# First two token tiles normalised by GpSimd, x loaded ahead of the weights, and a new order of the first projections

## What was changed

GpSimd normalises tiles 0 and 1, and makes the low parts of the first two query pieces and of the rest of the first query chunk; VectorE did all of these. The load of tile 2 is issued second on SyncE's queue, ahead of the weights, and tile 3 alone on ScalarE's (they were one load there). TensorE runs 9 warming matmuls instead of 13, starts the key on the first sequence before it turns the second, and takes the matmuls on the low part of x (`project_rest`) later. ScalarE makes the first high x part ahead of its third weight piece instead of behind it, and makes the rest of the first query chunk after the first two swaps.

```diff
--- before.py
+++ after.py
@@ -63,14 +63,14 @@
 CHUNK_NO = {(w, i): n for n, (w, i, _) in enumerate(CHUNKS)}
 SLOTS = 3
 FIRST_CHUNKS = 5
-HIGH_ORDER = (1, 0, 2, 3, 4, 5, 6, 7, 8, 9) + tuple(range(10, len(CHUNKS)))
+HIGH_ORDER = (0, 1, 2, 3, 4, 5, 6, 7, 8, 9) + tuple(range(10, len(CHUNKS)))
 
 
 
 FIRST = ((2, 0, D), (1, 0, D), (1, D, 2 * D))
 FIRST_OF = {n: at for n, _, at in FIRST}
-WARM_FIRST, WARM_NEXT = 13, 1
-LOW_ON_DVE = (1, 0, 2, 3)
+WARM_FIRST, WARM_NEXT = 9, 1
+LOW_ON_DVE = (0, 2, 3)
 
 
 
@@ -192,10 +192,11 @@
 
 
         x_loaded = [sem(f"x_loaded{i}") for i in range(NSEQ)]
-        x0_loaded = [sem(f"x0_loaded{t}") for t in range(2)]
+        x0_loaded = [sem(f"x0_loaded{t}") for t in range(TT)]
         ident_loaded, tables_loaded = sem("ident_loaded"), sem("tables_loaded")
         first_loaded = [sem(f"first_loaded{i}") for i in range(len(FIRST))]
         first_hi, first_lo = sem("first_hi"), sem("first_lo")
+        first_lo_pool, xn_pool = sem("first_lo_pool"), sem("xn_pool")
         decay_loaded = [sem(f"decay_loaded{i}") for i in range(4)]
         had_loaded = sem("had_loaded")
         w_loaded = [sem(f"w_loaded{s}") for s in range(SLOTS)]
@@ -293,6 +294,7 @@
                 sp.dma_start(decay_sb[:, 4 * i:4 * i + 4, :], decay[i]).then_inc(decay_loaded[i], 16)
 
             sp.dma_start(x_sb[:, 0, :], x[0, :, 0, :]).then_inc(x0_loaded[0], 16)
+            sp.dma_start(x_sb[:, 2, :], x[1, :, 0, :]).then_inc(x0_loaded[2], 16)
             load_first(0)
             load_first(1)
             load_first(2)
@@ -305,7 +307,8 @@
             sp.dma_start(had_raw[:], hadamard).then_inc(had_loaded, 16)
             load_x(2)
             load_decay(1)
-            sp.wait_ge(first_lo, len(FIRST))
+            sp.wait_ge(first_lo, 1)
+            sp.wait_ge(first_lo_pool, len(FIRST) - 1)
             load_chunk(3)
             load_decay(0)
             load_chunk(4)
@@ -343,7 +346,7 @@
             def transpose_norm(dst, full, i, k):
                 for t in range(TT):
                     if i == 3:
-                        pe.wait_ge(xn_dve, TT + t + 1)
+                        pe.wait_ge(xn_dve, TT // 2 + t + 1)
                     else:
                         pe.wait_ge(xn_act, TT * (i - 1) + t + 1)
                     last = pe.transpose(dst[:, t * P:(t + 1) * P], xn[:, t, k * P:(k + 1) * P], ident_sb[:])
@@ -352,7 +355,7 @@
             def turn_first(b):
                 o = lin_bank(LIN_NO[("X", 0, b)])
                 for t in (2 * b, 2 * b + 1):
-                    pe.wait_ge(xn_dve, t + 1)
+                    pe.wait_ge(xn_dve if b else xn_pool, t % 2 + 1)
                     for k in range(KD):
                         at = k * SEQ + t % 2 * P
                         last = pe.transpose(o[:, at:at + P], xn[:, t, k * P:(k + 1) * P], ident_sb[:])
@@ -365,13 +368,20 @@
             def turn(i, k):
                 transpose_norm(lin_wait(("X", i, k)), lin_full, i, k)
 
+            def wait_low_first(kind, h):
+
+                if kind == "K":
+                    pe.wait_ge(first_lo, 1)
+                else:
+                    pe.wait_ge(first_lo_pool, 1 + h)
+
             def project(item):
 
                 kind, c, h = item
                 o = lin_wait(item)
                 chunk = ("wk", 0) if kind == "K" else ("wq", h // 4)
                 if h < 2 - (kind == "K"):
-                    pe.wait_ge(first_lo, 1 if kind == "K" else 2 + h)
+                    wait_low_first(kind, h)
                 else:
                     wait_low_weights(pe, CHUNK_NO[chunk])
                 at = (AT_K if kind == "K" else AT_Q) + h * KD * P
@@ -393,6 +403,12 @@
                     a = slice(at + k * P, at + (k + 1) * P)
                     pe.matmul(o[:, i], w_hi[:, a], xt_hi[:, k, i], start=k == 0, stop=False)
                     pe.matmul(o[:, i], w_lo[:, a], xt_hi[:, k, i], start=False, stop=False)
+
+            def project_rest(item, b):
+                kind, c, h = item
+                o = lin_bank(LIN_NO[item])
+                at = (AT_K if kind == "K" else AT_Q) + h * KD * P
+                i = slice(b * SEQ, (b + 1) * SEQ)
                 for k in range(KD):
                     pe.wait_ge(lin_free, LIN_NO[("X", 0, b)] + 1)
                     a = slice(at + k * P, at + (k + 1) * P)
@@ -529,12 +545,16 @@
             warm(WARM_FIRST)
             pe.wait_ge(ident_loaded, 16)
             turn_first(0)
+            warm(WARM_NEXT)
+            project_part(("K", 0, 0), 0)
             turn_first(1)
-            project_part(("K", 0, 0), 0)
+            project_part(("Q", 0, 0), 0)
+            project_rest(("K", 0, 0), 0)
             project_part(("K", 0, 0), 1)
-            project_part(("Q", 0, 0), 0)
+            project_rest(("Q", 0, 0), 0)
+            project_rest(("K", 0, 0), 1)
             project_part(("Q", 0, 0), 1)
-            warm(WARM_NEXT)
+            project_rest(("Q", 0, 0), 1)
             project(("Q", 0, 1))
             project_values(0, 0)
             project_values(0, 1)
@@ -735,17 +755,17 @@
                             swap(item)
 
             act.dma_start(x_sb[:, 1, :], x[0, :, 1, :]).then_inc(x0_loaded[1], 16)
-            act.dma_start(x_sb[:, 2:4, :], x[1]).then_inc(x_loaded[1], 16)
+            act.dma_start(x_sb[:, 3, :], x[1, :, 1, :]).then_inc(x0_loaded[3], 16)
             act.dma_start(ident_sb[:], ident).then_inc(ident_loaded, 16)
             high_first(0)
             high_first(1)
+            high_x_first(0)
             high_first(2)
-            high_x_first(0)
             high_x_first(1)
-            high_weights(1)
             high_weights(0)
             swap(("K", 0, 0))
             swap(("Q", 0, 0))
+            high_weights(1)
             high_weights(2)
             high_rope(("K", 0, 0))
             swap(("Q", 0, 1))
@@ -885,6 +905,19 @@
                 pool.wait_ge(rope_hi, r + 1)
                 pool.tensor_tensor(lo, qk[:, r % 2, :], hi.bitcast(F32), ALU.subtract).then_inc(rope_lo_pool, 1)
 
+            def low_first(i):
+                n, a, b = FIRST[i]
+                at = CHUNKS[n][2]
+                pool.wait_ge(first_hi, i + 1)
+                pool.tensor_tensor(w_lo[:, at + a:at + b], w_raw[:, n % SLOTS, a:b],
+                                  w_hi[:, at + a:at + b].bitcast(F32), ALU.subtract).then_inc(first_lo_pool, 1)
+
+            def norm_first(t):
+
+                pool.wait_ge(rstd_done, 1)
+                pool.tensor_scalar(xn[:, t, :], x_sb[:, t, :], mean_var[:, t, 0:1], rstd[:, t:t + 1],
+                                   ALU.subtract, ALU.mult).then_inc(xn_pool, 1)
+
             def low_weights(n):
                 _, _, at = CHUNKS[n]
                 a = FIRST_OF.get(n, 0)
@@ -914,7 +947,12 @@
             pool.memset(o_hi[:, 0, :, :].bitcast(F32), 0.0).then_inc(zeroed, 1)
             pool.wait_ge(half_set, 1)
             inverse_deviation(0, slice(0, 2))
+            norm_first(0)
+            norm_first(1)
             inverse_deviation(1, slice(2, TT))
+            low_first(1)
+            low_first(2)
+            low_weights(1)
             rope_add(("Q", 0, 0))
             rope_add(("Q", 0, 1))
             low_rope(("Q", 0, 0))
@@ -969,7 +1007,7 @@
                 half = i % HALVES
                 if i >= HALVES:
                     dve.wait_ge(x2_done, BH * half + t // 2 + 1)
-                elif i == 0 and t < 2:
+                elif i == 0:
                     dve.wait_ge(x0_loaded[t], 16)
                 else:
                     dve.wait_ge(x_loaded[BH * half + t // 2], 16)
@@ -1161,14 +1199,10 @@
             tile_mean(0, 2)
             tile_mean(0, 3)
             add_eps(0, slice(2, TT))
-            norm_apply(0, (0, 1))
             low_first(0)
             norm_apply(0, (2, 3))
             low_x_first(0)
-            low_first(1)
             low_x_first(1)
-            low_first(2)
-            low_weights(1)
             low_weights(0)
             dve.wait_ge(tables_loaded, 32)
             rotate(("K", 0, 0))
```

## The computation

```python
def reference(x, wq, wk, wv, wo, W1, W2, W3):
    x = x + attn(layernorm(x), wq, wk, wv, wo)
    return x + ffn(layernorm(x), W1, W2, W3)

# attn: 16 query heads, 4 key/value heads, 128 wide
q, k, v = x @ wq.T, x @ wk.T, x @ wv.T      # split into heads
q, k = rope(q), rope(k)                     # x * cos + rotate_half(x) * sin
# per head h: causal linear attention with decay lam_h = 2 ** (-8 (h + 1) / 16)
o[i] = sum over j <= i of exp(-lam_h * (i - j)) * (q[i] . k[j]) * v[j]
return o @ wo.T

# ffn: hidden 1024; fwht is the normalised Walsh-Hadamard transform
return fwht(silu(x @ W1.T) * (x @ W3.T)) @ W2.T
```

## Baseline

| | us |
|---|---|
| time, median of 3 runs (range) | 268.05 (267.92 to 268.21) |
| profiled execution, span | 265.9 |
| TensorE matmul busy | 260.6 (98%) |
| VectorE busy | 204.3 (77%) |
| ScalarE busy | 167.7 (63%) |
| GpSimd busy | 141.6 (53%) |
| share of the chain that ended last: TensorE, VectorE, issue, ScalarE | 87%, 9%, 2%, 1% |

### Its profile

How to read it: one execution, slowest core, us unless ns; L and a number is a source line. 1 busy time by engine, 2 the same in 40 slices (tenths; PEclk the granted TensorE clock), 3 DMA queues, 4 the chain that set the end, 5 groups by cost and what they waited for, 6 DMA issues and landing times.

```text
span 265.9 us, 4254 instructions
## 1 busy us (share of the span) xinstructions
PE 260.6 (98%) x1506; PEld 228.1 (86%) x1506; DVE 204.3 (77%) x339; ACT 167.7 (63%) x282; POOL 141.6 (53%) x102
## 2 busy tenths in 40 slices
PE   7998999999999999999999999999999999999995
PEld 6877788888989889788988889898898879988895
DVE  4999999999979898679899787995477984153333
ACT  3896997977897666655876868974362551043230
POOL 3067874878889366335687897899329100000000
PEclk9999999999999999999999999999999999999999
DMA  6952242032220000000020020200000001100002
GB/s 214 333 222 81 80 159 81 17 140 81 79 79 2 2 1 0 2 0 2 0 79 0 2 79 2 81 0 2 0 0 2 0 0 42 40 0 2 0 0 79
DMA packets 5779, 13.23 MB, mean 50 GB/s; under 512 B 640, under 2 KB 2816, under 8 KB 5760
## 3 DMA queue, kind: packets, MB, share of 16 engines
q1 hardware_dynamic: 5040, 12.26, 13.2%
q10 hardware_dynamic: 720, 0.72, 0.8%
HBM read 11.93 MB, written 1.05 MB: 49 GB/s over the span
## 4 chain that ended last, share of the span: by engine, by line
PE 87%; DVE 9%; issue 2%; ACT 1%; POOL 0%; DVEq 0%; POOLq 0%
PE bank L333 29%; PE bank L334 28%; PE bank L335 27%; PE bank L363 2%; PE bank L349 1%; DVE v_hid L1042 1%; DVE w_lo L1023 1%; DVE rope_b L1117 1%; DVE rope_a L1053 1%; DVE stats L978 1%; DVE rope_b L1061 1%; DVE x_sb L1141 1%; DVE xn L1009 1%; DVE xt_lo L1036 0%; DVE w_lo L1137 0%
## 5 line engine op out<-in xcount | busy, mean ns | idle before, releaser
L879 POOL TENSOR_TENSOR qk<-rope_a,rope_b 128x512 f32<-128x512 f32 x34 | 47.2, 1390 | 32.4 <-DVE rope_b L1061 32.2
L333 PE MATMUL bank<-xt_hi,w_hi 128*128 128x512 f32 x140 | 55.2, 395 | 1.0 <-DVE v_hid L1042 0.9
L334 PE MATMUL bank<-xt_lo,w_hi 128*128 128x512 f32 x140 | 54.7, 391 | 0.0
L335 PE MATMUL bank<-xt_hi,w_lo 128*128 128x512 f32 x140 | 54.5, 389 | 0.0
L886 POOL TENSOR_TENSOR q_hid<-qk,q_hid 128x512 fp32r<-128x512 f32 x29 | 39.2, 1362 | 9.5 <-ACT q_hid L691 9.4
L698 ACT ACTIVATE p_hi<-bank 128x512 fp32r<-128x512 f32 x48 | 28.7, 598 | 14.3 <-DVE bank L1093 13.3
L333 PE MATMUL bank<-w_hi,o_hi 128*128 128x256 f32 x128 | 36.2, 283 | 0.0
L334 PE MATMUL bank<-w_lo,o_hi 128*128 128x256 f32 x128 | 36.2, 283 | 0.0
L335 PE MATMUL bank<-w_hi,o_lo 128*128 128x256 f32 x128 | 36.2, 283 | 0.0
L1061 DVE TENSOR_TENSOR rope_b<-rope_b,sin_sb 128x512 f32<-128x512 f32 x40 | 36.0, 900 | 0.0
L1053 DVE TENSOR_TENSOR rope_a<-bank,cos_sb 128x512 f32<-128x512 f32 x40 | 27.4, 685 | 9.9 <-ACT rope_b L683 9.3
(11 more groups left out here) (90 smaller groups left out, 615.6 us busy)
## 6 DMA issues: line engine op xcount, KB each, us to landing
w_raw<-in_w SPq DMA_DIRECT2D x6, 512.0 KB, 3.2
decay_sb<-in_decay SPq DMA_DIRECT2D x4, 512.0 KB, 4.3
w_raw<-in_wo SPq DMA_DIRECT2D x4, 512.0 KB, 3.7
w_raw<-in_wq SPq DMA_DIRECT2D x3, 512.0 KB, 3.3
out<-x_sb SPq DMA_DIRECT2D x6, 128.0 KB, 1.8
w_raw<-in_wv SPq DMA_DIRECT2D x1, 512.0 KB, 5.6
x_sb<-in_x SPq DMA_DIRECT2D x2, 256.0 KB, 6.1
w_raw<-in_wk SPq DMA_DIRECT2D x1, 384.0 KB, 6.0
```

What stands on the lines that cost most here:

```text
L333: pe.matmul(o, a_hi, b_hi, start=first, stop=False, skip_group_check=shared)
L334: pe.matmul(o, a_hi, b_lo, start=False, stop=False, skip_group_check=shared)
L335: return pe.matmul(o, a_lo, b_hi, start=False, stop=last, skip_group_check=shared)
L879: pool.tensor_tensor(qk[:, r % 2, :], rope_a[:, r % 2, :], rope_b[:, r % 2, :], ALU.add).then_inc(rope_sum_pool, 1)
```

## Expected

The bound was the chain through TensorE's stop at 20.96 us, released by VectorE's low value parts; the terms moved it by -0.3 to +0.5, most likely +0.05, giving 268.1 us, range 267.3 to 268.8.

## On the chip

Run time went up by 1.9%.

| | before | after |
|---|---|---|
| time, median (range), us | 267.99 (267.76 to 268.21) | 273.06 (272.33 to 274.04) |
| profiled execution, span, us | 265.9 | 270.5 |
| mean granted TensorE clock | 1.000 | 0.987 |
| ScalarE starts its first half swap, us | 10.48 | 14.55 |
| TensorE starts the second half of the queries, us | 20.96 | 25.53 |

The changed kernel is slower: ratio 1.0192, 95% interval 1.0165 to 1.0219, or 5.07 us by the medians. A ratio is not the quotient of the two medians and differs from it by up to 0.4%; beside the first four experiments the kernel before had a median of 267.99 us, beside the last two of 268.05. The two profiled executions were timed at 267.92 and 272.33 us.

A forecast was written before the change was run, and what follows sets the result against it.

The forecast's parts named there:

- a gain in the opening reaches the end only if VectorE gets to its low value parts sooner: Second half of the queries: starts at 20.96 us, released by VectorE's subtractions ending at 20.92; otherwise TensorE merely waits longer.
- VectorE has no slack from the third rotation to its low value parts, and ScalarE none from its second high x part to the third swap: Before the stop: VectorE without slack from 15.87 to 20.92 us, ScalarE without pause from 8.70 to 15.70.
- a 128x256 tile takes GpSimd 0.5 to 0.9 us: Opening, tiles 0 and 1: estimated from a 1.82 us 128x512 pass; two tiles carry GpSimd from 5.11 to 6.1 to 6.9.
- the sum: TensorE's stop at 20.96 us: all terms together move it by -0.3 to +0.5 us, most likely +0.05.
- the first sequence's transposes come about 0.5 us sooner: TensorE's opening: the first sequence is turned about 0.5 us earlier than in the kernel before.
- the gain that was to let key and query finish no later than before: TensorE's key and query: the first sequence, about 0.5 us earlier, offsets the second sequence's high part, 0.1 to 0.8 later.
- tiles 2 and 3 are normalised 0.1 to 0.8 us later: VectorE's opening: tiles 2 and 3 could begin at 6.9 to 7.7 us instead of 6.84; second high part 0.1 to 0.8 later.
- VectorE is rid of low weights: VectorE before 12 us: two low weight pieces and part of a chunk removed, but ScalarE's swaps set the rotations.
- The rival that was named: Opening: GpSimd tile about 0.4 us, two swaps 0.6 us sooner, lighter VectorE follows, giving 267.4 us; faster had chance 0.33.

The follow-up runs named there:

- the first four experiments: Changed kernel with TensorE kept busy on zeros, 272.01 us; with norm on VectorE, 271.10, plus 12 warming matmuls, 271.04; kernel before with 9 warming matmuls, 268.28.
- the last two: Changed kernel with norm and low weights on VectorE, 12 warming matmuls, 268.47 us; kernel before with tiles 0 and 1 normalised by GpSimd, 269.91.

## Review

### Why the prediction was wrong

The prediction was 268.1 us, in a range of 267.3 to 268.8; the changed kernel took 273.06, 5.07 us more than the kernel before. The main cause is the normalising of tiles 0 and 1 on GpSimd, 2.67 us where VectorE took 0.73. It costs in two ways: it delays the chain that ends at the stop, TensorE's wait before the second half of the queries, and it leaves TensorE idle around the first transposes (1.84 us before them, 0.71 between them), after which its clock fell to half; with the norm on VectorE and the same 9 warming matmuls the idle time before them was 0.86 us and the clock held there. Moving it alone, in the kernel before, cost 1.3 us in executions with the clock held (269.3) and 1.9 us by the medians (269.91 against 268.05). Counting executions with the clock held: the loads and the new order alone 268.2 us, with GpSimd's low weights added 268.9, with GpSimd's normalising added too and TensorE kept busy on zeros 270.6, and the changed kernel as it is, whose four executions all lost the clock, 273.1. From 268.0 that is +0.2 (order and loads; 0.1 against the kernel before as timed beside it), +0.7 (low weights on GpSimd), +1.7 (norm on GpSimd) and +2.4 (the clock), 5.0 in all. The middle terms rest on two to seven executions each.

- That a gain in the opening reaches the end only if VectorE gets to its low value parts sooner: right, and for a loss too. TensorE's start after them moved from 20.96 to 25.53 us, the span by 4.6.
- That VectorE has no slack from the third rotation to its low value parts, and ScalarE none from its second high x part to the third swap: right. With the norm moved to GpSimd in the kernel before, and nothing else, the second deviation ended 1.7 us later, and the first swap and the stop each came 1.45 us later.
- That a 128x256 tile takes GpSimd 0.5 to 0.9 us: this term of the sum was mis-sized, and with it the outcome. The two passes took 2.67 us, 1.47 and 1.22, against 0.41 each on VectorE. The first began together with a VectorE subtraction; with only this move made in the kernel before, both took 1.22 to 1.23, the second with VectorE idle, so VectorE beside it is not why the pass is slow. The estimate scaled down the time of a two-input addition of 128x512, but the work was another instruction, a one-input one with a subtract and a multiply by per-partition values. A two-input subtraction of 128x256 took 0.73 us in the same run, inside the estimated range: the scaling by size held, the carrying over from one operation to the other did not. The Trainium skill, GPSIMD Engine Reference, section 4.1 Engine selection, calls two-input elementwise operations on GpSimd about 2x slower than on VectorE and one-input ones roughly line-rate. The two-input figure agrees (0.73 against 0.42 us, 1.7x); the one-input one does not hold for this instruction (1.22 against 0.41 us in the passes with nothing in their way, 3.0x), and the measurement decides.
- That the first sequence's transposes come about 0.5 us sooner: wrong, from the same term. They began at 6.89 us for 6.79, the next two only at 8.01, and the first high part of x at 8.74 for 7.42. So the gain that was to let key and query finish no later than before wasn't there.
- That tiles 2 and 3 are normalised 0.1 to 0.8 us later: measured 1.85 us later (8.69 for 6.84), from the same term, and the pass itself took 1.14 us instead of 0.73 beside GpSimd's low weights. The second high part of x then ended at 12.17 instead of 8.70, with the key's first matmuls now ahead of the second sequence's transposes, and both at half clock.
- TensorE's clock was not in the sum: a longer wait of TensorE was counted as a wait and nothing more, and its idle time around the first transposes not at all. It was not free: from about 7.8 to 14.6 us the granted clock was 0.50 (1.2 GHz), and with extra matmuls on zeros in the gaps the two executions of four that held the clock took 270.5 and 270.8 instead of 273.1. The Trainium skill, TensorE: Matmul & The Clock Gate, Part 1: The HAM clock gate, gives 1.2 GHz as the level at the start and after idling and 2.4 GHz as the level after sustained work, and says that the same kernel can differ from run to run; the traces agree, with 0.50 and 1.00 and with executions of one kernel at 0.992 and 1.000.
- The cut from 13 to 9 warming matmuls is not to blame by itself: alone in the kernel before it gave 268.28 us, ratio 0.9993 (0.9967 to 1.0020).
- That VectorE is rid of low weights counted for nothing, as forecast, but the move had a price that was left out: ScalarE now rounds the rest of the first query chunk after two swaps, so GpSimd's subtraction fell beside a VectorE product, which took 1.19 us instead of 0.68. This 0.5 us is the rest of the 4.57 by which the stop ended later (the first swap was 4.07 late). With those subtractions back on VectorE the product took 0.68 again.
- The rival that was named (GpSimd takes a tile in 0.4 us: 267.4) was on the wrong side, and the range had no room for a tile pass of over 1 us.

So the norm is the largest part but not all. With only the norm put back on VectorE the changed kernel took 271.1 us by the median, 2.0 less, and 268.7 in the one execution of ten that held the clock: the wait at the stop was 2.1 us, 0.9 before, and in the profiled execution the clock fell behind it. Whether the clock in the opening falls from the idle time before the first transposes, from that between them, or from both is open: in the one trial all gaps were shortened together (the first from 1.84 to 1.03 us). It may also hang on when the clock first rose: in both traces that lost it in the opening, the spacing of the warming matmuls puts that at 4.1 to 4.4 us, in the kernel before only after 6 us. Why GpSimd's pass is so slow, by its two operations or its per-partition operands, wasn't tried.

### What to carry to other kernels

Before moving an operation to GpSimd, take a duration of the same instruction there; a row of another instruction, scaled by size, can be off by a factor of two. Before calling TensorE's idle time free, look at how long the gap becomes in one piece, at every place where it will grow: here, with a wait that had gone from 0.9 to 2.1 us, 15 executions of 20 lost the clock somewhere (the changed kernel with the norm back on VectorE and 9 or 12 warming matmuls), most of them over 2 us with it, where the kernel before lost it in one of 38. And an engine that is made to arrive earlier at a wait that another engine ends gains nothing and makes that gap longer.

### What the runs showed of the hardware

- GpSimd's tensor_scalar with subtract and multiply by per-partition values, 128x256 float32: 1.22 us, and 1.47 in one pass that began together with a VectorE subtraction; VectorE's: 0.41.
- A half-clock stretch behind a single wait of 2.1 us, with TensorE busy before and after it, stands in two traces; the one with the extra matmuls on zeros has it about 3.4 us long (24.9 to 28.3). These two executions took 2.6 and 2.4 us more than those of the same kernel with the clock held (273.21 against 270.6, 271.09 against 268.69). A third trace has a wait of 2.12 us and keeps its clock, so the wait alone does not decide it.
- The same half-clock stretch in the opening of the kernel before with 9 warming matmuls, 7.6 to 11.0 us, cost next to nothing (268.43 against 268.28): TensorE had a wait behind it (before the second half of the queries) that took the delay up.
- The PEclk column reads 1.00 from the start, while the first warming matmuls of 512 columns start 0.43 us apart and later matmuls of this size 0.23: in the first microseconds the spacing tells the rate and that column does not.
- Of GpSimd and VectorE, the one that began a pass later was often held up until the other's pass was nearly over, where both read only SBUF. VectorE's sin product took 1.19 us instead of 0.68 and its norm of one tile 0.81 instead of 0.40, each begun while GpSimd subtracted low weights; GpSimd's addition took 2.21 us instead of 1.29, begun 0.16 us into a VectorE subtraction of 128x1024 that itself took 1.22, as it does alone (1.23). It is not so for every pair: a VectorE subtraction of 128x256 begun during GpSimd's norm took 0.41 us, and neither was slowed.
